# Attention tiles in wide and narrow pairs, and the late query, key and value products in one bank

### What is the reference?

```python
q = mu @ Wq + bq; k = mu @ Wk + bk; v = mu @ Wv + bv
scores = einsum('bnd,bmd->bnm', q, k) / sqrt(D)      # B, N, D = 4, 1024, 128
scores = where(causal_mask, -inf, scores)
topk_v, topk_i = top_k(scores, 8)
attn = softmax(sparse)                                # -inf but for the eight
glob = einsum('bnm,bmd->bnd', attn, v)
x = layernorm(x + concat([local_msgs, glob]) @ Wo + bo)
# then: rms norm, a router that picks 2 of 8 experts per token,
# up and down products of the experts, weighted sum, residual, layernorm
```

### What does the change do?

The order of the tiles becomes pairs: in the first three sequences places 4, 3, 5, 2, 6, 1, 7, 0, in the last 7, 3, 6, 2, 5, 1, 4, 0. Every odd step then has a tile of at most four blocks, which fills bank 2 and leaves bank 3 unused. The nine late products go into bank 3, one a step in steps 2 to 10, each after the one before it has been stored.

```diff
-ORDER = [(s, i) for s in range(B) for i in (range(BT) if s % 2 == 0 else range(BT - 1, -1, -1))]
+HALF = BT // 2
+ORDER = [(s, i) for s in range(B) for k in range(HALF)
+         for i in ((HALF + k, HALF - 1 - k) if s < B - 1 else (BT - 1 - k, HALF - 1 - k))]
...
+        LATE_STEP = 2
+        LATE = (CHUNKS - AHEAD_QKV) * 3
...
             def late_qkv(u):
-                if u == 11:
-                    qkv(15, 1)
-                    qkv(16, 3)
-                elif u == 12:
-                    qkv_freed(15)
-                    qkv(17, 1)
-                    qkv_freed(16)
-                    qkv(18, 3)
-                elif u == 13:
-                    qkv_freed(18)
-                    qkv(19, 3)
-                elif u == 14:
-                    qkv_freed(17)
-                    qkv(20, 1)
-                    qkv_freed(19)
-                    qkv(21, 3)
-                elif u == 15:
-                    qkv_freed(21)
-                    qkv(22, 3)
-                elif u == 16:
-                    qkv_freed(20)
-                    qkv(23, 1)
+                if LATE_STEP <= u < LATE_STEP + LATE:
+                    n = AHEAD_QKV * 3 + u - LATE_STEP
+                    if u > LATE_STEP:
+                        qkv_freed(n - 1)
+                    qkv(n, 3)
...
-                if u == 20:
-                    qkv_freed(CHUNKS * 3 - 1)
...
+                if LATE_STEP <= u < LATE_STEP + LATE:
+                    store_qk(AHEAD_QKV * 3 + u - LATE_STEP, 3)
...
-                if u in (13, 15, 17):
-                    store_v(5 + (u - 13) // 2, 1)
+                if LATE_STEP <= u < LATE_STEP + LATE and (u - LATE_STEP) % 3 == 2:
+                    store_v(AHEAD_QKV + (u - LATE_STEP) // 3, 3)
```

### What did one profiled run look like?

The page is one execution under the profiler, slowest core; times in us unless marked ns, Lnnn a source line. Parts: engine busy times, 40 slices in busy tenths (PEclk is TensorE's granted clock), DMA queues, the critical chain, the costliest instruction groups (busy, mean ns, idle before and its releaser), DMA issues.

```text
span 356.1 us, 7386 instructions
## 1 busy us (share of the span) xinstructions
PE 271.2 (76%) x1618; PEld 208.5 (59%) x1619; DVE 256.7 (72%) x1041; ACT 200.3 (56%) x531; POOL 178.2 (50%) x173
## 2 busy tenths in 40 slices
PE   4998958989998797977535886899799899890000
PEld 1554645668766575866434775688688688670000
DVE  0648769997959999989683885477567677660794
ACT  2747765675757687856523544356456456551166
POOL 0586850000073753555667777556546646643730
PEclk9999999999999899989655999899989999997555
DMA  7950000000014310011114424422312213103935
GB/s 208 342 148 2 0 1 3 0 0 3 0 55 160 147 32 30 25 39 32 39 53 107 108 69 126 125 69 85 96 45 83 82 52 83 44 31 95 367 99 147
DMA packets 26067, 28.76 MB, mean 81 GB/s; under 512 B 5029, under 2 KB 20647, under 8 KB 25652
## 3 DMA queue, kind: packets, MB, share of 16 engines
q1 hardware_dynamic: 20196, 17.28, 16.6%
q0 software_dynamic: 4848, 10.60, 8.8%
q10 hardware_dynamic: 992, 0.53, 0.6%
HBM read 17.27 MB, written 11.58 MB: 81 GB/s over the span
## 4 chain that ended last, share of the span: by engine, by line
PE 43%; DVE 18%; issue 14%; POOL 9%; DMA 5%; ACT 5%; SPq 4%; DVEq 0%; POOLq 0%; ACTq 0%
PE PS L553 7%; PE PS L431 6%; POOL spare L1284 5%; PE PS L537 5%; PE PS L539 4%; PE PS L538 4%; PE PS L406 4%; PE PS L546 3%; PE PS L418 3%; POOL spare L1288 3%; DVE pr L894 2%; PE PS L528 2%; DMA wup<-in_muT 2%; DMA kT<-expert_out 1%; DMA xg<-buckets 1%
## 5 line engine op out<-in xcount | busy, mean ns | idle before, releaser
L1311 POOL DMA_INDIRECT buckets<-rows,posi x64 | 64.8, 1013 | 90.7 <-DVE posi L1020 69.0
L1322 POOL DMA_INDIRECT expert_out<-sil,xg x71 | 69.5, 979 | 46.5 <-issue 28.9
L1172 DVE TENSOR_TENSOR hh<-PS,sg 128x256 f32<-128x256 f32 x71 | 30.1, 424 | 28.1 <-ACT sg L771 26.8
L771 ACT ACTIVATE sg<-PS 128x256 f32<-128x256 f32 x71 | 27.2, 383 | 38.5 <-PE PS L539 38.5
L553 PE MATMUL PS<-wdn,hT 128*128 x284 | 45.2, 283 | 0.6 <-DVE sil L1192 0.6
L431 PE MATMUL PS<-vp,pT 128*128 128x128 f32 x288 | 39.7, 285 | 3.7 <-DVE xres L906 3.7
L406 PE MATMUL PS<-kT,qT 128*128 128x512 f32 (+3 forms) x96 | 38.3, 510 | 3.5 <-ACT kT L621 2.7
L553 PEld LDWEIGHTS PS<-wdn,hT 128*128 128x128 f32 x284 | 38.5, 197 | 1.5 <-issue 1.1
L431 PEld LDWEIGHTS PS<-vp,pT 128*128 128x128 f32 x288 | 36.0, 198 | 4.8 <-issue 3.7
L537 PE MATMUL PS<-spare,xgl 128*128 x71 | 36.1, 509 | 0.9
L660 ACT ACTIVATE ex<-PS,nbias 128x128 f32<-128x128 f32 (+7 forms) x32 | 23.7, 739 | 20.2 <-DVE nbias L888 19.9
(11 more groups left out here) (169 smaller groups left out, 608.0 us busy)
## 6 DMA issues: line engine op xcount, KB each, us to landing
xg<-buckets SPq DMA_DIRECT2D x71, 65.5 KB, 1.9
xres<-in_mu POOLq DMA_DIRECT2D x1, 2048.0 KB, 12.7
wup<-in_wupT SPq DMA_DIRECT2D x1, 2048.0 KB, 7.9
qT<-expert_out SPq DMA_DIRECT2D x8, 256.0 KB, 5.1
kT<-expert_out SPq DMA_DIRECT2D x8, 256.0 KB, 6.1
out<-kT SPq DMA_DIRECT2D x8, 256.0 KB, 2.3
expert_out<-sil,xg POOLq DMA_INDIRECT x71, 2.3
wup<-in_muT SPq DMA_DIRECT2D x1, 1024.0 KB, 10.0
```

Of the source, the lines that this page charges most:

```text
L1172: tt(hh[:, r % 2, :], PS[:, 1 + r % 2, 0:HIDDEN], sg[:, r % 2, :], ALU.mult).then_inc(S_h, 1)
L1311: gp.indirect_dma_start(buckets, bass.IndirectOffsetOnAxis(ap=posi[:, g % SLOTS, k, t:t + 1], axis=0), rows[:, g % SLOTS, t, k, :], None). ...
L1322: gp.indirect_dma_start(ydram, bass.IndirectOffsetOnAxis(ap=xg[:, r, D:D + 1].bitcast(I32), axis=0), yo[:, r, :], None, bounds_check=PAIRS ...
```

### How long did it take before?

| | |
|---|---|
| time, median of 3 runs | 358.19 us (357.19 to 359.07) |
| the profiled execution | 358.01 us, span 356.1 us |
| granted TensorE clock, mean | 0.904 |
| PE busy | 271.2 us (76%) |
| DVE busy | 256.7 us (72%) |
| ACT busy | 200.3 us (56%) |
| POOL busy | 178.2 us (50%) |

### What was predicted before the run?

The prediction took VectorE to bound the attention. Of about 7 us idle some 5.5 come back and new waits cost 2, so 3.5 us are saved: 354.7 us, between 349 and 361.

### Did it help?

The kernel now needs 3.4% more time.

The changed kernel took 371.04 us (median of 10 runs, 366.21 to 374.16), the kernel before, beside it, 357.19 us: 13.9 us slower, outside the predicted range. The ratio, 1.0341 with a 95% interval from 1.0291 to 1.0391, is that of the fast runs alone (six of the ten, some 12.2 us above the kernel before), and the profiled run of the changed kernel is not one of them.

The account below looks back on a forecast made before the run.

Parts of the forecast that it names:

- VectorE bounds the attention, and that its end sets the start of the experts: Attention, 50 to 170 us: VectorE 97 to 100% busy in most stretches; experts start only after it.
- wide beside narrow is close to a tie between the engines, with 2 us of new waits in all: After narrow probabilities, TensorE nearly ties with VectorE: perhaps 0.3 us waiting in half the pairs; new waits cost 2 us.
- the late products fit into TensorE's slack and give back 5.5 of the 7 us idle: After wide probabilities: nine late products, one a step, fit while VectorE scans; about 5.5 of 7 us idle come back.
- The way to the other side that the prediction named: TensorE about a microsecond late for wide scores in all 16 pairs: about 362 us; slower had chance 0.24.
- the 7 us of old idle time: VectorE's idle time between 80 and 110 us, about 7 us, of which about 5.5 were to come back.

### Why was the prediction wrong?

The main cause of the 13.9 us is the order of the tiles. With all query, key and value products made before the attention, the pairs took 389.6 us and the old order 375.7 us: the order alone costs 14.0 us. VectorE does the same 108 us of work in both; in pairs it is idle for 18.5 us of the attention and in the old order for 8.2. A part of this goes through TensorE's clock, which was 0.92 in the pairs and 0.98 in the old order; how large a part was not measured there.

**That VectorE bounds the attention, and that its end sets the start of the experts**, was right as read. The attention ends 13.2 us later and the experts' first rows begin to arrive 14.8 us later; nothing is won back behind it.

**That wide beside narrow is close to a tie between the engines, with 2 us of new waits in all**: this step failed. VectorE's idle time in the attention grew by 10.3 us (8.2 to 18.5) where the order alone was changed, and by 11.0 us in the changed kernel. The prediction set an attend (the product of a wide tile's probabilities with the values) of up to 1.8 us and scores of up to 1.4 us against two narrow scans, a wide one and about a microsecond of small operations. In the trace of the changed kernel, between the end of narrow probabilities (three blocks) and the next wide scores TensorE needs 4.2 us and VectorE has 2.5 us to do, so VectorE waits. Two things made the estimate too kind. The scores that were read as six blocks in 1.08 us were those of five; six take 1.29 us in the changed kernel, and eight, the tile at place 7 of the third sequence in the kernel before, 1.72 us (start us, us, what):

```profile
126.55 1.72 PE PS L406 x4
```

And the sum for TensorE left out the narrow tile's own transposes (three of them, 0.3 us) and what was left of the late product in front of them (0.7 us). A pair has two halves, one step for the wide tile and one for the narrow, and a slack in one does not pay for the other: TensorE may not start on a tile's transposes before its probabilities are made, and VectorE not on the next wide scan before its scores are made, so each half lasts as long as its slower engine. The changed kernel alternates visibly. Stretches of 5 us, PE busy first and DVE third:

```profile
90.00:95.00 5.00, 5.00 (x37) 4.11 (x36) 1.87 (x5) 1.90 (x6) 0.00 (x0) 1.00 0.00 2
95.00:100.00 5.00, 1.86 (x14) 1.35 (x13) 5.00 (x33) 2.14 (x6) 0.00 (x0) 1.00 0.87 311
100.00:105.00 5.00, 5.00 (x24) 3.31 (x25) 3.73 (x23) 3.71 (x13) 0.00 (x0) 0.66 0.25 108
```

TensorE is fully busy while VectorE waits, then VectorE is fully busy while TensorE waits. (In the first of these stretches the wait is for late values.) In the old order tiles of nearly equal width stand side by side, so that an engine's heavy step meets a heavy step of the other; that this is why it waits less is an argument, and what was measured is 2.7 us of waits for scores there against 9.7 in pairs, both with all products made before the attention. A kernel in which the wide attend was moved behind the transposes of the next wide tile (all products made before the attention, six places for the stored transposes and not four) got 5.2 us back and had 2.3 us of waits for scores instead of 9.7, at a clock of 0.96 instead of 0.92. That points to the place of the wide attend as one part, though the two added places for transposes were not tried alone; what makes up the other 9 us or so against the old order was not isolated, and the waits left there have four different ends.

**What the prediction left out was the clock.** In the changed kernel TensorE stands still for about 2.5 us while it waits for some narrow probabilities (2.52 and 2.54 us at two of them), and at 133 us, behind the second of these, its granted clock is 0.50, which is 1.2 GHz of 2.4. An attend of twelve matmuls then takes 2.79 us and not 1.56. The mean clock in the attention fell from 0.97 to 0.93. With unused matmuls, which compute nothing that is needed, put into four such steps of the changed kernel it was 1.00, the attention was 5.7 us shorter than in the profiled run of the changed kernel, and VectorE's added idle time was 5.5 us instead of 11.0. The kernel took 366.2 us, 9.9 us above the kernel before instead of 13.9 by the medians; by the two ratios (1.0277 and 1.0341) the gain is 2.3 us, and their intervals overlap, so a share of 2 to 4 us is likely rather than certain. The Trainium skill, in "TensorE: Matmul & The Clock Gate", section "Part 1: The HAM clock gate", names these two levels and says that the engine's recent activity sets them; this trace agrees, with 0.50 behind the idle time and 1.00 once the engine had been given work.

**That the late products fit into TensorE's slack and give back 5.5 of the 7 us idle**: nothing came back. Without these products the attention is 5.7 us shorter in the old order (121.6 to 115.9) and 6.4 us in the pairs (133.3 to 126.9), so spread over the pairs they cost there about what they cost before. Moving them all ahead of the attention cost the kernel 17.7 us in the old order (375.7 less 357.9) and 17.9 us in the pairs (31.7 us above the kernel before instead of 13.9): no difference that the runs show. And in the old order VectorE's idle time in the attention fell only from 12.2 to 8.2 us when the products left it, so their leaving alone did not give back 5.5. The wait of 5.9 us for values in the changed kernel is real in the trace, but of the shorter of its two parts (2.74 us) some 1.7 us ran while TensorE was still at the wide scores that VectorE needed next. What taking that wait alone away would bring was not tried.

**The way to the other side that the prediction named**, TensorE late for the wide scores in every pair, is what happened in the main: the waits for scores behind the first grew from 2.5 to 8.3 us. It was priced at 362 us; its price lacked the clock and took the 7 us of old idle time as won.

### What carries over to other kernels?

Where two engines hand work to each other inside a step, put tiles side by side whose heavy steps fall together on both; in this kernel mixing wide and narrow evened out the widths and still added 10 us of waits, as each half step was bound by its own slower engine. Before counting a slack, follow one tile from hand to hand and ask what the engine may start on in it. And where TensorE comes to idle ahead of its work, price that work at the clock that the trace shows behind such idle times.

### What did the runs show of the hardware?

- TensorE's granted clock fell to half behind idle times of about 2.5 us, and a few unused matmuls (six of 512 columns, 1.46 us together) in four of these idle times kept it at full speed. Not every such idle time had a fall behind it: one of 2.71 us in the kernel before (to 46.90 us) stands in a clock of 1.00 from 40 to 60 us, while in the changed kernel the same idle time (to 46.62 us) was followed by 0.50 from 48 to 50 us. With the same matmuls also in steps without idle time the kernel took 371.5 us, against 366.2.
- Nine products of about 0.9 us each, moved ahead of the attention, delayed VectorE's first scan by 24.9 us in the old order (47.52 to 72.43 us) and shortened the attention by 5.7 us (121.6 to 115.9), so the kernel lost 17.7 us. In the earlier stage (20 to 75 us) TensorE then waited 17.0 us, in seven waits of up to 3.8, ahead of value products for ScalarE's evictions of queries; in the kernel before that wait was 1.2 us.
